# A decoder layer on one core: the second layer norm moved from the stream behind a small product

**Profiler page.** One profiled execution on the slowest core, in us unless ns is written; L12 is line 12 of the kernel. 1 busy time (PEld: TensorE's weight loads), 2 busy tenths in 40 slices (PEclk: granted clock), 3 DMA queues, 4 the chain that ended last, 5 costly groups with the idle time before them and its releaser, 6 DMA issues.

```text
span 2830.5 us, 53621 instructions
## 1 busy us (share of the span) xinstructions
PE 2480.9 (88%) x16002; PEld 2200.2 (78%) x16002; DVE 2368.7 (84%) x4828; ACT 1598.4 (56%) x5058; POOL 1435.1 (51%) x1120
## 2 busy tenths in 40 slices
PE   3898989989898998989989898998988989889895
PEld 3787778788787887778877787887878877878785
DVE  6779888898888978889798888878889788887975
ACT  2384663747557475563746647475574745638463
POOL 5264453645546364464645536355464644636441
PEclk8899999999999999999999999999999999999997
DMA  5011121112212021121211212022120211211100
GB/s 188 17 57 49 53 97 46 68 38 76 75 46 82 29 84 61 53 83 49 70 47 53 97 46 76 30 76 75 46 87 34 76 60 53 90 46 62 52 31 30
DMA packets 51348, 175.99 MB, mean 62 GB/s; under 512 B 5024, under 2 KB 5152, under 8 KB 46752
## 3 DMA queue, kind: packets, MB, share of 16 engines
q1 hardware_dynamic: 51104, 172.70, 17.4%
HBM read 139.13 MB, written 33.55 MB: 61 GB/s over the span
## 4 chain that ended last, share of the span: by engine, by line
PE 30%; DVE 23%; issue 20%; POOL 17%; ACT 8%; DMA 1%; POOLq 1%; DVEq 0%; ACTq 0%; SPq 0%
PE bank L344 7%; PE bank L346 7%; PE bank L345 7%; POOL e_buf L998 5%; POOL c_part L956 4%; DVE xa L1246 2%; POOL yr L1019 2%; PE bank L488 2%; DVE t_part L1196 2%; DVE xd_part L1146 2%; PE bank L446 2%; DVE xd_part L1152 2%; PE bank L397 2%; POOL xn_part L982 2%; ACT e_buf L682 2%
## 5 line engine op out<-in xcount | busy, mean ns | idle before, releaser
L760 ACT ACTIVATE e_buf<-bank,qmin 128x64 f32<-128x64 f32 x1024 | 311.7, 333 | 165.5 <-DVE e_buf L1323 165.5
L344 PE MATMUL bank<-ct_part,t_part 128*128 128x256 f32 x1024 | 316.3, 309 | 84.9 <-DVE t_part L1196 84.9
L344 PE MATMUL bank<-m_part,t_part 128*128 128x256 f32 x1024 | 313.3, 306 | 48.8 <-DVE t_part L1370 48.1
L998 POOL TENSOR_TENSOR e_buf<-e_buf,qrden 128x512 f32<-128x512 f32 x256 | 269.7, 1057 | 103.7 <-DVE qrden L1338 97.7
L346 PE MATMUL bank<-ct_part,t_part 128*128 128x256 f32 x1024 | 297.7, 291 | 0.0
L345 PE MATMUL bank<-ct_part,t_part 128*128 128x256 f32 x1024 | 297.0, 290 | 0.0
L346 PE MATMUL bank<-m_part,t_part 128*128 128x256 f32 x1024 | 289.0, 282 | 0.0
L345 PE MATMUL bank<-m_part,t_part 128*128 128x256 f32 x1024 | 288.7, 282 | 0.0
L693 ACT ACTIVATE t_part<-bank 128x512 fp32r<-128x512 f32 x256 | 149.9, 599 | 238.6 <-PE bank L346 224.7
L344 PEld LDWEIGHTS bank<-ct_part,t_part 128*128 128x128 f32 x1024 | 202.6, 198 | 95.3 <-DVE t_part L1196 72.5
L943 POOL TENSOR_TENSOR xt_part<-raw,xt_part 128x512 fp32r<-128x512 f32 x128 | 169.3, 1327 | 190.7 <-DVE xd_part L1152 129.6
(11 more groups left out here) (165 smaller groups left out, 8594.4 us busy)
## 6 DMA issues: line engine op xcount, KB each, us to landing
raw<-in_xt SPq DMA_DIRECT2D x64, 512.0 KB, 3.5
raw<-in_ctx SPq DMA_DIRECT2D x64, 512.0 KB, 4.6
xa<-in_x SPq DMA_DIRECT2D x64, 512.0 KB, 3.7
raw<-in_ctxt SPq DMA_DIRECT2D x64, 512.0 KB, 3.3
out<-x SPq DMA_DIRECT2D x32, 1024.0 KB, 3.8
vb<-in_bv_v SPq DMA_DIRECT2D x1, 1024.0 KB, 7.9
x<-in_bt SPq DMA_DIRECT2D x1, 1024.0 KB, 8.7
x<-in_art SPq DMA_DIRECT2D x1, 544.0 KB, 7.8
```

Source lines behind the costliest of these rows:

```text
L344: mm(dst, stat(HI), mov(HI), start=first, stop=False)
L760: one = activation(e_buf[:, o + h * LD:o + (h + 1) * LD], bank("q", s)[:, h * LD:(h + 1) * LD], ACT.Exp, bias=qmin[:, s % 2, h:h + 1], sca ...
L998: tt(v, v, qrden[:, n % 2, :].unsqueeze(2).to_broadcast([P, LH, LD]), ALU.mult).then_inc(q_norm, 1)
```

**Old kernel.**

| what | before |
|---|---|
| measured time, median of 3 (range) | 2829.09 us (2826.98 to 2831.16) |
| span of the profiled execution | 2830.5 us |
| busy: TensorE, VectorE, ScalarE, GpSimd | 2480.9, 2368.7, 1598.4, 1435.1 us |
| norm pieces of `x2` on VectorE (L1246) | 64, of 541 to 1456 ns; of all pieces of this line the shortest 527 ns |
| norm pieces of `x2` on ScalarE (L748) | 64, median 803 ns |
| copy of the small product to `md` (L725, ScalarE) | 16, median 285 ns |
| gates' first difference (L1262, VectorE, 128x8) in the round shown below | 2.09 us, beside a GpSimd split of 2.39 us |
| next GpSimd split in that round (L964), behind the pair shown below | starts at 1082.18 us, 2.37 us long |
| TensorE waits for the residual sum before a transpose (L446 on L1221) | 51.6 us in 15 waits |

**Task.**

```python
def reference(x, ctx, ...):                       # x, ctx: (16, 256, 2048) float32
    x = layernorm(x + attn(x, bv_q, bv_k, bv_v))  # 4 heads, sigmoid scores, causal
    x = layernorm(x + xattn(x, ctx, Wq, Wk, Wv, Wo, bo, g))   # 8 heads, linear attention
    x = layernorm(x + ffn(x, router_w, A, B))
    return x

def layernorm(x, eps=1e-5):
    return (x - mean(x)) / sqrt(var(x) + eps)

def ffn(x, router_w, A, B):                       # 4 experts of rank 16, the best 2 used
    logits = x @ router_w.T
    gates = softmax(top2(logits))                 # the others at -inf
    mid = einsum('tf,erf->ter', x, A)
    deltas = einsum('ter,eor->teo', mid, B) * 4.0
    return einsum('te,teo->to', gates, deltas)
```

**Patch.** The norm is no longer applied to `x2`. The transposes read the raw sum as soon as it is written, and the small product is of the raw stream. Behind it ScalarE scales each half of the product by the row's scale, in its bank, and VectorE adds the row's `-mean * scale` times the column sums of A and the router (`a_total`, made once in the first round; `a_shift`, made each round before `residual`). The sum with the output multiplies `x2` by the row's scale at the same time; the mean is left in, since the third norm takes it out.

```diff
             def x2_turned(i, j):
-                pe.wait_ge(ln_done[1], (i - 1) * CH + j // 2 + 1)
-                pe.wait_ge(x2_normed, (i - 1) * CH + j // 2 + 1)
+                pe.wait_ge(*freed(i - 1, "yt", j))
                 free(i, "x2t", j)
...
+            def a_totals():
+
+                pe.wait_ge(a_summed, 1)
+                free(0, "asum")
+                mm(bank("asum")[:, 0:ARW], halfmask[:, 1, :], md[:, 0, :], start=True,
+                   stop=True).then_inc(bank_full[bank_of("asum", 0)], 1)
...
             def md_copy(i):
                 act.wait_ge(*full(i, "midt"))
-                activation(md[:], bank("midt")[:, 0:T].rearrange("p (t n) -> p t n", t=CT_)[:, :, 0:ARW],
-                           ACT.Copy).then_inc(bank_free[bank_of("midt", 0)], 1)
+                act.wait_ge(ln_nmr[1], i)
+                for t in range(CT_):
+                    m = bank("midt")[:, t * P:t * P + ARW]
+                    activation(m, m, ACT.Copy, scale=rstd[:, 1, t:t + 1]).then_inc(md_scaled, 1)
...
-            def x2_norm(i, c):
-
-                if c == 0:
-                    act.wait_ge(ln_nmr[1], i)
-                cols = slice(c * 512, (c + 1) * 512)
-                activation(x2[:, 1, cols], x2[:, 1, cols], ACT.Identity, bias=nmr[:, 1, 1:2],
-                           scale=rstd[:, 1, 1:2]).then_inc(x2_normed, 1)
...
                 if ffn:
-                    x2_norm(i, 0)
-                    x2_norm(i, 1)
                     x2t_hi_parts(i, 0)
                     x2t_hi_parts(i, 1)
-                    x2_norm(i, 2)
-                    x2_norm(i, 3)
                     x2t_hi_parts(i, 2)
                     x2t_hi_parts(i, 3)
...
             def late_split():
                 dve.wait_ge(late_loaded, 16 * 7)
                 split(wq, w_staged, CT_, -1.0)
+                link(v.tensor_reduce(md[:, 0, :], ar_staged.rearrange("p (n e) -> p e n", n=NT_), AX.X, ALU.add))
+                dve.sem_inc(a_summed, 1)
                 split(ar, ar_staged, NT_)
...
+            def a_shifts(i):
+
+                for t in range(CT_):
+                    v.tensor_scalar(a_shift[:, t, :], a_total[:], nmr[:, 1, t:t + 1], None, ALU.mult)
+
+            def md_shift(i):
+
+                dve.wait_ge(md_scaled, i * 2)
+                v.tensor_tensor(md[:], bank("midt")[:, 0:T].rearrange("p (t n) -> p t n", t=CT_)[:, :, 0:ARW],
+                                a_shift[:], ALU.add).then_inc(bank_free[bank_of("midt", 0)], 1)
...
                 dve.wait_ge(*full(i, "delta", k))
-                v.tensor_tensor(x2[:, t, cols], x2[:, t, cols], bank("delta", k)[:, :],
-                                ALU.add).then_inc(bank_free[bank_of("delta", k)], 1)
+                v.scalar_tensor_tensor(x2[:, t, cols], x2[:, t, cols], rstd[:, 1, t:t + 1], bank("delta", k)[:, :],
+                                       ALU.mult, ALU.add).then_inc(bank_free[bank_of("delta", k)], 1)
...
                 if ffn:
                     ln_finish(i - 1, 1)
-                    x2_norm(i, 0)
+                    a_shifts(i)
                 residual(i, 0)
                 if ffn:
-                    x2_norm(i, 1)
                     x2t_lo_parts(i, 0)
-                    x2_norm(i, 2)
                     x2t_lo_parts(i, 1)
-                    x2_norm(i, 3)
-                if ffn:
                     x2t_lo_parts(i, 2)
                     x2t_lo_parts(i, 3)
...
                 if ffn:
+                    md_shift(i)
                     gates(i)
                     gate_mid(i)
```

More of the change, by code:

```diff
@@ L40, in bank_of @@
             "q": n % 3, "qt": 3 + n % 2, "y": 5 + 2 * (n % 2), "yt": 6,
-            "x2t": (6, 7, 4)[n % 3], "mid": 5, "midt": 3, "gated": 2, "delta": (6, 7, 5, 4)[n % 4]}[stage]
+            "x2t": (6, 7, 4)[n % 3], "mid": 5, "asum": 2, "midt": 3, "gated": 2, "delta": (6, 7, 5, 4)[n % 4]}[stage]
 def products(ffn, rest):
@@ L65, in products @@
     out += turned(3, 0, 1) + [("g", 3, 0)] + heads("mt", 2, 3) + turned(3, 2, 3) + heads("mt", 3, 3)
+    if not ffn:
+        out += [("asum", 0, 0)]
     for s in range(NT_):
@@ L154, in build @@
         md = sb("md", [P, CT_, ARW])
+        a_total = sb("a_total", [P, ARW])
+        a_shift = sb("a_shift", [P, CT_, ARW])
         msum = ybuf[:, 3, :]
@@ L234, in build @@
         gate_order = sem("gate_order")
-        x2_normed, x3_begun = sem("x2_normed"), sem("x3_begun")
+        x3_begun = sem("x3_begun")
+        a_summed, md_scaled = sem("a_summed"), sem("md_scaled")
         RAW = [("xt", 0), ("c", 0), ("c", 1), ("c", 2), ("c", 3), ("xt", 1),
@@ L595, in heads @@
                     pe.wait_ge(weights_ready, 1)
+                    a_totals()
                 q_product(i, 0)
@@ L893, in rest @@
             def rest(i):
-                for c in range(CH):
-                    x2_norm(i, c)
                 for j in range(8):
@@ L1338, in q_factors @@
                 v.reciprocal(qrden[:, n % 2, :], qden[:, n % 2, :]).then_inc(q_rden, 1)
-            def x2_norm(i, c):
-                ln_apply(x2, 1, 0, slice(c * 512, (c + 1) * 512))
             def linear(i, nxt):
@@ L1520, in heads @@
                 q_factors(i, 1)
+                if not ffn:
+                    dve.wait_ge(*full(0, "asum"))
+                    v.tensor_scalar(a_total[:], bank("asum")[:, 0:ARW], 2.0, None,
+                                    ALU.mult).then_inc(bank_free[bank_of("asum", 0)], 1)
                 q_min_sub(i, 2)
```

**Outcome.** New time over old: 1.0056, so slower.

The changed kernel takes 2849.99 us (median of 8, 2845.74 to 2854.39). The kernel before took 2834.54 us in the 8 executions beside it (2824.97 to 2842.87). The ratio is 1.0056, with a 95% interval of 1.0037 to 1.0075: slower by 0.56%, or 15.5 us, where the prediction had 5 us less and 2838 us as its upper bound. An execution more than 1.5% above the fastest of the same kernel counts as slow and is left out; that was one, of 2857.76 us, in the last experiment.

A forecast was written before the change was run, and what follows sets the result against it. Behind the second norm a chain over VectorE, TensorE and ScalarE was taken to bind; 7.5 us saved in rounds and 2 to 3 at the end, against 4 for output sums and 1 to 2 setup, gave about -5: 2824 us, range 2804 to 2838.

The forecast's parts named there:

- the changed round is shorter: In each of 15 rounds, behind the second norm: 0.5 us less a round, 7.5 us in all, before the added costs.
- The two products with the mean: In the first norm piece's place on VectorE: meet the same wait under GpSimd's splits and end about 0.2 us earlier.
- The new form of the sum with the output: scalar_tensor_tensor for the plain sum: 0.07 to 0.1 us more on each of 8 pieces, perhaps half felt, 4 us.
- The longer way to the gates: Two scalings and the small product's shift add about 0.4 us before the gates; a GpSimd split should swallow it.
- The setup: The column sum made in the setup costs 1 to 2 us.
- The end: Behind the last round, norms of 1.92 us and a 1.52 us wait fall away: 2 to 3 us net less.
- The path that was feared: Second product with the mean slips behind GpSimd's 2.37 us split, holding the residual back 2 us every round: about 2857 us.
- TensorE's first transpose gets its bank from the residual sum: At the round's head, TensorE, standing 3.70 us, waits for that sum, so what is removed lies mostly beside the path.

The follow-up runs named there:

- the last experiment: The changed kernel without the column sums of A and the router, the shift by the mean made with zeros: 2838.49 us, ratio 1.0012 to the kernel before.

**Why the prediction was wrong.**

**The main cause is the clock that TensorE was granted.** The kernel before took 2834.54 us and the changed one 2849.99 us; the prediction had summed 5 us less than before. It added up durations of operations and waits, as if every round ran at the same clock: the clock was put at nothing, without a reason. That is the step that failed. In the trace the rounds of both kernels have a short form near 170 us and a long one near 174 us with nearly the same work, and the mean granted clock differs: 0.97 to 0.99 against 0.96 to 0.97. The changed kernel has 8 long rounds (over 173 us) among its first 14, the kernel before 5. The 15 rounds take 2583.27 us instead of 2568.91 us, 14.4 of the 17.7 us that the profiled executions differ by. That the added work was not the reason is shown by a run with one more VectorE operation in each round, of some 0.6 us on the path. It made the changed kernel faster, 2818.77 us instead of 2849.99 us, and its first 14 rounds all took 170.63 to 170.85 us. With two such operations it took 2840.61 us, and its rounds alternated between 170.8 and 174.0 us. The change shortened the short round by 0.26 us; that a shift of the timing of this order brought the other mix is the best account of these runs, but no run took that shift alone.

What a long round loses can be read product by product. This is the changed kernel's timeline of TensorE in a round of 169.97 us; each row has its start and its duration in us, and in brackets the idle time before it:

```profile
431.20 0.73 PE L499 MATMUL bank<-b,m_part 128*128 128x512 f32 x2 [0.23 <-DVE m_part L1307]
431.76 0.39 PE L349 MATMUL bank<-c_part,wk 128*128 128x512 f32 x1
432.00 0.39 PE L350 MATMUL bank<-c_part,wk 128*128 128x512 f32 x1
```

and this the same place in a round of 174.04 us:

```profile
949.50 0.99 PE L499 MATMUL bank<-b,m_part 128*128 128x512 f32 x2 [1.85 <-DVE m_part L1307]
950.29 0.63 PE L349 MATMUL bank<-c_part,wk 128*128 128x512 f32 x1
950.72 0.63 PE L350 MATMUL bank<-c_part,wk 128*128 128x512 f32 x1
```

The next fence cuts three stretches out of each of these two rounds, at the same distances from their start (0, 34 and 86 us), the round of 169.97 us first. The columns are start:end, length, busy us of PE, PEld, DVE, ACT and POOL, granted clock, DMA share and rate:

```profile
395.83:407.83 12.00, 8.30 (x55) 7.32 (x54) 8.55 (x13) 4.41 (x7) 9.30 (x7) 0.86 0.32 115
429.83:440.83 11.00, 10.77 (x59) 9.12 (x59) 9.55 (x18) 4.24 (x12) 3.81 (x3) 1.00 0.01 1
481.83:493.83 12.00, 10.61 (x77) 10.02 (x78) 8.86 (x18) 4.38 (x16) 4.98 (x4) 1.00 0.46 176
...
913.14:925.14 12.00, 8.38 (x50) 7.75 (x49) 7.70 (x11) 3.82 (x6) 8.43 (x7) 0.72 0.34 124
947.14:958.14 11.00, 9.15 (x36) 7.27 (x35) 8.82 (x20) 2.14 (x6) 3.79 (x3) 0.84 0.01 1
999.14:1011.14 12.00, 9.48 (x63) 8.76 (x62) 8.84 (x14) 3.59 (x15) 4.79 (x2) 0.86 0.58 221
```

The products of the keys start 0.23 us apart in the one and 0.43 us apart in the other. There the first ran at 2.4 GHz throughout; the second had part of the stretch at 1.2 GHz (0.84 in the mean), after TensorE had stood 1.85 us for the gated product (L499, the feed-forward's product with B). The whole loss lies in these three places. VectorE's operations come at the same distance from the start of both rounds at first; behind the first place the long round is 0.9 us late, behind the second 2.4 us, and behind the third 4.1 us, at which it stays to its end. TensorE's waits are the same in both rounds, but for the one ahead of the gated product (0.2 and 1.9 us). The first reduction (L1327) behind the third place, in the timeline of VectorE, starts 91.10 and 95.20 us behind the start of its round:

```profile
486.93 0.69 DVE L1327 TENSOR_REDUCE qmin<-bank 128x8 f32<-128x512 f32 x1 [0.25 <-PE bank L351]
1008.34 0.69 DVE L1327 TENSOR_REDUCE qmin<-bank 128x8 f32<-128x512 f32 x1 [1.36 <-PE bank L351]
```

Whether a stand is followed by a stretch at 1.2 GHz differs from round to round, and so does where it falls. The stand of 3.6 us at the head of a round is there in every round of the changed kernel, the one ahead of the gated product was 0.23 us in one of these two rounds and 1.85 us in the other, and the runs with added operations show that a shift of some tenths of a microsecond per round decides it. Nor does every such stretch cost time: in the run with one added operation a round with one some 29 us behind its start took 170.64 us, and a round without it 170.67 us.

The Trainium skill says on the page "TensorE: Matmul & The Clock Gate", under "What's actually happening", that the watch on TensorE's activity runs free and does not start anew with a kernel. The runs agree that the same program can come out differently: executions of one program, the changed kernel with zeros in place of the column sums, went from 2813.84 to 2848.45 us.

**The terms that were right.** At equal clock the changed round is shorter, as forecast: the shortest takes 169.95 us against 170.21 us, 0.26 us, where the terms of the sum came to 0.5 us less some 0.27 us. That the two agree so well is partly luck, since one of these terms was wrong by more than half. The two products with the mean meet the GpSimd splits as the norm piece did and take 1.38 us instead of 1.45 us; that term had been 0.2 us, and it was 0.07 us. The Trainium skill states on the page "SBUF — State Buffer", under "Who interferes with whom", that tensor_scalar can need a port pair that VectorE shares with GpSimd, and that the later of the two then waits. The trace agrees: the same pair takes 0.42 us behind the last round, where GpSimd does nothing. The new form of the sum with the output costs 744 instead of 683 ns, 0.06 us a piece (forecast 0.07 to 0.1); how much of it is felt was not measured. The longer way to the gates was swallowed by a GpSimd split, as forecast: in the round shown, the first difference took 1.55 us instead of 2.09 us.

**The terms that were mis-sized.** The setup was put at 1 to 2 us and the stretch ahead of the first round grew by 4.1 us: the reduction over the columns takes 2.06 us on VectorE, and the first scale that GpSimd makes behind it comes at 131.4 instead of 129.5 us; then TensorE stands 2.35 us for the copied sums ahead of its first product of the queries. I had counted the reduction and overlooked this wait. The end was put at 2 to 3 us less and gave 0.7 us. The first low part did start sooner, but the next ones waited for ScalarE, 1.73, 1.44 and 1.23 us, where the kernel before had 1.73, 0.68 and 0.45 us, so the chain was no longer set by the norm.

**The path that was feared** did not come. The fear was that the second product with the mean slips behind GpSimd's next split and holds the residual sum back by 2 us a round. In the round shown the pair was done at 1090.52 us, just as that split started (1090.49 us), and the residual sum followed at once. In its place stood the way that the prediction did not name, the clock.

**Where the larger gain lies.** The prediction was right that TensorE's first transpose gets its bank from the residual sum, not from the norm. The change freed the transposes from the norm, but left the residual sum behind the norm's finish and the two products with the mean on VectorE. With the residual sum put first, TensorE stood 0.82 us instead of 3.62 us, most rounds came to 167.1 us at a granted clock of 0.99, and the kernel took 2780.02 us, 0.9805 of the kernel before (interval 0.9776 to 0.9834). So the change as it stands took away a dependency and left the order that held the same place up. Against the changed kernel (2849.99 us) that is 70 us less: some 42 us are the shorter stand (2.8 us in each of 15 rounds); most of the other 28 us go with fewer long rounds.

What stays open: by which rule a given stand is followed by a stretch at 1.2 GHz was not tried, and the price of the column sums in the total could not be told from the spread of the run with zeros in their place. The residual sum was put first only in the changed kernel; what that order does in the kernel before was not run.

**What to carry to other kernels.**

In a loop whose rounds leave TensorE standing, cut the trace into rounds and read length and granted clock of each before an operation is priced: here rounds of one kernel differ by 4 us, more than every term per round of the sum. Here 0.6 us more per round took 31 us away, and another 0.6 us brought 22 us back, so time a small change also with a small padding before it is called good or bad. When a dependency is taken away, look at what the next engine in order does first; here the freed stage still waited for a sum that stood behind the work no longer needed, and with that sum moved the kernel took 2780.02 us instead of 2849.99 us.

**What was not expected of the hardware.**

An added VectorE operation of 0.6 us per round made the changed kernel 31 us faster (2849.99 to 2818.77 us) and held the first 14 rounds within 0.22 us of each other. With two of them the rounds took 170.8 and 174.0 us in turn. A stretch at 1.2 GHz some 29 us behind a round's start cost nothing (170.64 against 170.67 us), while those in three other places made a round 4.1 us longer.
